# Sums of the padded slots in a first pass over kept units: from VectorE to GpSimd

**Profile.** One profiled execution on the slowest core, in us unless ns is written; L12 is line 12 of the kernel. 1 busy time (PEld: TensorE's weight loads), 2 busy tenths in 40 slices (PEclk: granted clock), 3 DMA queues, 4 the chain that ended last, 5 costly groups with the idle time before them and its releaser, 6 DMA issues. The chain is left out here.

```text
span 11904.2 us, 90167 instructions
## 1 busy us (share of the span) xinstructions
PE 3666.8 (31%) x14212; PEld 2427.7 (20%) x14213; DVE 6743.4 (57%) x12448; ACT 1475.4 (12%) x2895; POOL 7495.3 (63%) x7840
## 2 busy tenths in 40 slices
PE   2212333332224555655000000005211111113987
PEld 1211222222112333433000000002111111112433
DVE  6455677774556777765556666655322222224877
ACT  1000111110000111111000000000000000002976
POOL 4676777775767777743677777770476777773023
PEclk7556666665567887877555555557555555556998
DMA  2255444453386667673374444450236433335866
GB/s 59 69 75 94 104 105 110 111 115 62 88 96 162 183 180 189 184 165 106 100 96 115 111 111 111 111 105 2 68 105 92 105 105 105 105 105 128 288 235 216
DMA packets 928522, 1422.47 MB, mean 119 GB/s; under 512 B 191108, under 2 KB 723306, under 8 KB 927992
## 3 DMA queue, kind: packets, MB, share of 16 engines
q0 software_dynamic: 277904, 662.94, 28.4%
q10 hardware_dynamic: 549664, 498.96, 14.6%
q1 hardware_dynamic: 100680, 257.93, 6.5%
HBM read 1064.18 MB, written 355.03 MB: 119 GB/s over the span
## 5 line engine op out<-in xcount | busy, mean ns | idle before, releaser
L819 POOL DMA_INDIRECT ring<-gat_table,index x3640 | 3475.2, 955 | 1261.6 <-issue 1046.9
L819 POOL DMA_INDIRECT ring<-b_table,index x1820 | 1734.2, 953 | 678.3 <-issue 526.0
L819 POOL DMA_INDIRECT ring<-kv_table,index x1820 | 1729.5, 950 | 601.4 <-issue 526.6
L961 PE MATMUL pairs<-hot_lo,hot_hi 128*128 128x128 f32 x6272 | 1089.5, 341 | 929.0 <-PEq L959 926.0
L961 PEld LDWEIGHTS pairs<-hot_lo,hot_hi 128*128 128x128 f32 x6272 | 1002.7, 246 | 1047.5 <-issue 1017.0
L1904 DVE TENSOR_TENSOR tb<-bt,att 128x1792 f32 x130 | 263.2, 2025 | 1676.1 <-DVEq L107 1676.1
L1926 PE MATMUL bt<-ident,ring 128*128 128x128 f32 x1820 | 417.4, 421 | 1945.5 <-PEq L107 1945.5
L954 PE MATMUL pairs<-nil 128*128 128x512 bf16 x784 | 328.9, 466 | 1918.3 <-PEq L107 1789.6
L935 DVE TENSOR_SCALAR hot_lo<-ramp,lo,col 128x128 f32<-128x128 f32 x3136 | 873.2, 355 | 0.0
L714 PE MATMUL tp<-ident,stage 128*128 128x128 f32 x196 | 49.0, 427 | 2460.2 <-DVEq L701 2426.0
L2059 ACT ACTIVATE r<-kept_ring,coef 128x448 f32<-128x448 f32 x1040 | 762.6, 758 | 190.5 <-ACTq L107 166.3
(11 more groups left out here) (410 smaller groups left out, 6879.9 us busy)
## 6 DMA issues: line engine op xcount, KB each, us to landing
kept_ring<-kept SPq DMA_DIRECT2D x260, 896.0 KB, 4.7
dense_weights<-dstage ACTq DMA_DIRECT2D x392, 512.0 KB
layer_out<-dense_weights ACTq DMA_DIRECT2D x98, 1568.0 KB
kept<-tb ACTq DMA_DIRECT2D x132, 896.0 KB, 3.8
ring<-gat_table,index POOLq DMA_INDIRECT x3640
ring<-kv_table,index POOLq DMA_INDIRECT x1820
ring<-b_table,index POOLq DMA_INDIRECT x1820
col<-turned ACTq DMA_DIRECT2D x400, 32.0 KB
```

Source lines behind the costliest of these rows:

```text
L819: pool.indirect_dma_start(self.ring[:, r * UG + i, :], None, self.table, bass.IndirectOffsetOnAxis(self.index[:, half, at:at + 1], 0)).the ...
L961: mm = pe.matmul(self.ps[:, b, i * P:(i + 1) * P], self.hot_hi[:, u, 4 * b + i, :], self.hot_lo[:, u, 4 * b + i, :], start=False, stop=Fal ...
```

**Old kernel.**

| | us |
|---|---|
| median of 3 runs | 11876.77 |
| lowest, highest | 11870.55, 11889.13 |
| the profiled execution | 11906.11 |
| its span in the trace | 11904.2 |
| first batch statistics of the pass start | 10902.3 |
| last batch statistics of the pass start | 11354.3 |

**Computes.**

```python
e = (x_dst - x_src) @ theta_w.T + x_src @ phi_w.T
e = relu(_bn(e, bn0_g, bn0_b))          # batch norm over all edges
e = e @ fc1_w.T
e = relu(_bn(e, bn1_g, bn1_b))          # batch norm over all edges: mean and variance of the product
agg = segment_sum(e, dst, num_segments=n)
x = agg / maximum(cnt, 1.0)[:, None]
return relu(x + h)
```

**Modification.** VectorE's own batch keeps only the copy of the product from PSUM to `ext` and then signals `ext_ready`. GpSimd, for each of the 7 batches, multiplies `ext` by `pads`, adds the product to a running row `tot[:, 0]`, multiplies again by `ext`, and adds that to `tot[:, 1]`: four operations on 128 x 896. VectorE reduces the two rows of `tot` to two columns once, at the end of the pass, after waiting for GpSimd.

```diff
-        own, prod = (flat2(k.out[:, i * B7:(i + 1) * B7, :]) for i in range(2))
-        pad_sums = s.sb("pad_sums", [P, NB, 2])
+        own = flat2(k.out[:, 0:B7, :])
+        prod, tot = (k.out[:, i * B7:(i + 2) * B7, :].rearrange("p (q w) c -> p q (w c)", q=2) for i in (1, 3))
...
+        @block.gpsimd
+        def _(pool):
+            c = Chain(pool, pch)
+            with source.few(pool):
+                c(pool.memset(tot, 0.0))
+                c.reset()
+                with pool.Fori(0, NB) as b:
+                    pool.wait_ge(ext_ready, 1)
+                    pool.sem_inc(ext_ready, -1)
+                    part = ext[:, ds(b * W7, W7)]
+                    c(pool.tensor_tensor(prod[:, 0, :], part, pads[:, ds(b * W7, W7)], ALU.mult))
+                    c.go(pool.tensor_tensor(tot[:, 0, :], tot[:, 0, :], prod[:, 0, :], ALU.add))
+                    c(pool.tensor_tensor(prod[:, 1, :], part, prod[:, 0, :], ALU.mult))
+                    c(pool.tensor_tensor(tot[:, 1, :], tot[:, 1, :], prod[:, 1, :], ALU.add))
+                    c.reset()
+                pool.sem_inc(pads_summed, 1)
...
                 c(dve.tensor_copy(part.rearrange("p (h c) -> p h c", h=2), d[:, :, 0:BLK]))
                 dve.sem_inc(d_free, 1)
-                for q in range(2):
-                    c(dve.tensor_tensor(prod, part, prod if q else pads[:, ds(b * W7, W7)], ALU.mult))
-                    c.go(dve.tensor_reduce(flat2(pad_sums[:, ds(b, 1), q:q + 1]), prod, AX.X, ALU.add))
-                c(dve.drain())
+                dve.sem_inc(ext_ready, 1)
                 c.reset()
...
-                c.go(dve.tensor_reduce(sums[:, 4:6], pad_sums[:, :, :].rearrange("p b q -> p q b"), AX.X, ALU.add))
+                dve.wait_ge(pads_summed, 1)
+                c.go(dve.tensor_reduce(sums[:, 4:6], tot, AX.X, ALU.add))
```

More of the change, by code:

```diff
@@ L2071, in edge_spread @@
         fold = flat2(source.slots[:, :, :])[:, 0:CAP * 4 * S].rearrange("p (g h) -> p g h", h=2)
-        own, prod = (flat2(k.out[:, i * B7:(i + 1) * B7, :]) for i in range(2))
-        pad_sums = s.sb("pad_sums", [P, NB, 2])
+        own = flat2(k.out[:, 0:B7, :])
+        prod, tot = (k.out[:, i * B7:(i + 2) * B7, :].rearrange("p (q w) c -> p q (w c)", q=2) for i in (1, 3))
         e1, d = s.ps("e1", [P, 2 * S, 512]), s.ps("d", [P, 2, 512])
-        ch, product, bank_free, own_ready, own_free, d_done, d_free = (k.sem(n) for n in (
-            "ch", "product", "bank_free", "own_ready", "own_free", "d_done", "d_free"))
+        ch, product, bank_free, own_ready, own_free, d_done, d_free, pch, ext_ready, pads_summed = (
+            k.sem(n) for n in ("ch", "product", "bank_free", "own_ready", "own_free", "d_done", "d_free", "pch",
+                               "ext_ready", "pads_summed"))
         block = st.enter_context(k.block())
         block.sync(source.sync)
+        @block.gpsimd
[14 more added lines that the diff above has]
+                pool.sem_inc(pads_summed, 1)
         @block.scalar
```

**Effect.** Run time stayed within half a per cent, down by 0.48%.

| | before | after |
|---|---|---|
| median, us | 11876.77 | 11817.87 |
| lowest to highest, us | 11870.55 to 11889.13 | 11808.69 to 11838.18 |
| the profiled execution, us | 11906.11 | 11838.18 |
| its span in the trace, us | 11904.2 | 11836.3 |

The time fell by 59 us, to 0.9952 of before (95% interval 0.994 to 0.9965).

What follows compares the result with a forecast made beforehand. VectorE was taken to hold the pipeline in the seven padded rounds, TensorE to bound them after the change. 11877 us, less 46 saved there, plus 2 for the final reduction, gave 11833 us, range 11822 to 11850.

Steps and rivals of the forecast that it cites:

- The saving, 46 us: In the first pass's seven padded rounds, each round falls from 20.3 to 13.7 us, saving 46 us in all.
- The closing reduction, 2 us: At the first pass's end, the final reduction reads 1792 elements, an estimated 2.5 us: +2 us, all on the path.
- GpSimd fits, and does not hinder: In padded rounds, GpSimd's 8.3 us fit inside 13.7; rival, mutual hindrance with VectorE at on-chip memory: 11889 us, given little chance.
- Why TensorE would not stop: In padded rounds, about 2.2 us pass with no bank read, while TensorE needs 3.0 us to fill four banks.
- the sum ended where the pass ends: Whole kernel: 11877 - 46 + 2 = 11833 us, with no term for the next pass.

**Why the prediction of 11833 us was wrong, though its mechanism held.**

The main cause of the outcome is the one that was forecast. In each of the first pass's seven padded rounds (those with an own batch) VectorE was away from the PSUM banks for 6.46 us, and TensorE stopped for 4.75 us and came back at the lower clock (0.50, that is 1.2 GHz, for a few us). With only the copy left to VectorE it is away for 1.77 us, TensorE stops for no more than 0.05 us a round, its mean granted clock is 1.00 in place of 0.86, and a round takes 13.82 us in place of 20.2 to 20.8. The first pass fell from 452.0 to 404.8 us. That is 47 of the 62.6 us that the traces differ by in and behind the pass (the median fell by 59), and with GpSimd's sums left out altogether the pass took 403.2 us, so it is owed to what VectorE no longer does.

Point by point:

- **The saving, 46 us: right.** Measured 47.2 and, in a second pair of traces, 46.3. The padded round was forecast at 13.7 us and took 13.82.
- **The closing reduction, 2 us: right.** It took 2.0 us where 2.5 had been estimated, and the way from the last `bn_stats` to the next pass's first product grew by 1.9.
- **GpSimd fits, and does not hinder: right.** Its four operations take 8.3 us of 13.82, and `bn_stats` stayed at 632 ns. That is shown for this pair of works only. In one other kernel, where VectorE formed the first start values of the next pass beside GpSimd, a VectorE multiplication took 2.83 us in place of 1.09 and a GpSimd operation 3.25 in place of 2.53.
- **Why TensorE would not stop: right result, wrong margin, and some luck.** The prediction put the absence at 2.2 us and counted four banks, and four relu buffers beside them, that last TensorE 3.0 us. With half of VectorE's sums left in, an absence of 4.24 us stopped TensorE for 2.53 us, where this count gives little over 1, and the pass took 428.7 us and not 414. VectorE frees the relu buffer too, so only four quarters are under way in all. The stop was the absence less 1.71 us in that kernel and in the kernel before, and with 1.77 us of absence 0.05 us were left of it: the pipeline bears 1.7 us, and the change comes to just that. With the 2.2 us forecast TensorE would have stopped for some 0.5 us a round (an estimate from these rows).
- **The step that failed: the sum ended where the pass ends.** The 11833 us are the time before, less the saving in the first pass, plus the closing reduction; everything behind that, the next pass above all, was taken as unchanged, without a reason. That part fell by a further 15.4 us (549.9 to 534.5), 17 with the longer reduction set aside. Two causes were found, and each was switched on and off by itself. In the next pass VectorE adds the products to sums for one batch of nodes after the other, with a loop of its own for each (the first band's loop, the second's, and so on), and GpSimd forms the values from which each sum starts.

The first, 8.6 us: GpSimd's first tensor arithmetic after the indirect loads waits for something of its own. Before, that fell into the next pass: its configuration came at 11371.4 and its first operation at 11380.1, and VectorE, which needs its values, began to add 13.6 us behind TensorE's first product. The change makes GpSimd pay it in the first pass, where nothing waits for it (10907.4 to 10914.2), and VectorE begins 5.0 us behind the product. One early multiplication by GpSimd (behind a memset) in the kernel before did the same (13.6 to 5.3 us); an early memset alone did not (13.3); holding GpSimd back by 8.5 us in the kernel after brought it back (13.7 us, and 544.5 us from the pass's end to the end of the span). The Trainium skill, GPSIMD Engine Reference, section Instruction dispatch, says that the first call to a freshly loaded kernel pays a load of about 6 us, 5.95 measured, with no visible instruction. The traces agree on the kind, and on the place behind the configuration, but have 6.8 to 9.8 us. That it is such a load is the page's word; the runs show only what pays it. What makes it due is open: in the next pass GpSimd alternates indirect stores and arithmetic without paying again.

The second, 6.5 us by the loops: VectorE's program ahead of its loops in the next pass got seven instructions shorter, and the loops moved. Where a certain place, each 128 instructions, falls within a loop, every turn takes about 0.18 us longer; 27 turns of the first band were freed of that (5.0 us), and 16 turns of the third band of half of it (1.5 us). Seven instructions that do nothing, put ahead of the loops in the kernel after, brought 5.1 us back, and 17 of them in the kernel before took 8 us away.

Together: 47.2 - 1.9 + 8.6 + 6.5 = 60.4 us, beside 62.6 us by the traces (452.0 + 549.9 less 404.8 + 534.5) and 59 by the medians. About 2 us stay unassigned; the kernel before with an early memset, whose loops and late start were as before, was shorter by 3.2 us too, so other parts of the next pass vary by as much. What the place each 128 instructions is was not settled: 80 us of this loop show one single packet of instruction loading, both before and after, so the loop is not loaded anew at each turn.

**What to carry to other kernels.**

When a change puts an idle engine to work, look also at that engine's next use: if its first operation there starts late behind no wait that the profile names, the new work may pay for it where it is free, and a single dummy operation of the same kind can do so too. Count buffers by who frees them: two sets of four that the last engine frees both are one set of four. And a change of a few instructions shifts all the code behind it, so a difference of some microseconds in a stage that was not touched can be its loops' place; compare such stages loop by loop before a cause is sought in the change.

**What the runs showed of the hardware.**

- A loop of VectorE with a certain place inside it, one each 128 instructions of its program, has a gap of 199 ns in place of 93 there (where it falls between two semaphore increments) and a branch of 300 to 320 ns in place of 209, at every turn and in every trace that has such a loop. A loop of 3.02 us takes up to 3.20 by that.
- With VectorE away from the banks for 6.46, 4.24 and 1.77 us TensorE stopped for 4.75, 2.53 and 0.05 us. Behind the stop its granted clock was lower in every round of the first case (0.50, 1.2 GHz, from 10961.5 to 10964.2 in one of them), in every second round of the second, and in none of the third; each such round took 1.6 us or more longer.
- GpSimd's first arithmetic after a stage of indirect loads started 6.8 to 9.8 us late, while a memset at the same point started at once, and later operations followed their configuration by 0.1 us, even 322 to 463 us of idle time later.
- GpSimd with operations on 128x896 at 2.09 us each, and VectorE with `bn_stats` from PSUM at 632 ns, ran side by side for 8.3 of each 13.8 us within 0.02 us of what each took otherwise (2.07 us with VectorE waiting, and 632 ns with GpSimd idle). A VectorE multiplication of 128x896 from on-chip memory beside GpSimd took 2.83 us in one kernel and 1.09 in another.
